# A fused decoder layer on one core: the low part of q made by VectorE from the projection's bank instead of by GpSimd from q's full copy

**Trace summary.** How to read it: one execution, slowest core, us unless ns; L and a number is a source line. 1 busy time by engine, 2 the same in 40 slices (tenths; PEclk the granted TensorE clock), 3 DMA queues, 4 the chain that set the end, 5 groups by cost and what they waited for, 6 DMA issues and landing times. The chain is left out here.

```text
span 1254.8 us, 28530 instructions
## 1 busy us (share of the span) xinstructions
PE 1159.8 (92%) x9365; PEld 919.5 (73%) x9370; DVE 1038.1 (83%) x2335; ACT 868.0 (69%) x1410; POOL 504.8 (40%) x910
## 2 busy tenths in 40 slices
PE   7878999999999999999999999998776899999997
PEld 5466777777777777777777777775433788888886
DVE  5279999999999999999999999996411889899985
ACT  0265788887888877888778888886442577667664
POOL 0534334443344333443334433342111555665652
PEclk9999999999999999999999999999757899999999
DMA  3137676656765567655776557764402132233231
GB/s 108 34 89 166 142 157 135 164 124 155 154 146 145 127 155 150 144 145 129 154 150 146 143 137 155 150 143 110 89 20 93 60 101 84 91 100 98 78 93 43
DMA packets 135740, 150.72 MB, mean 120 GB/s; under 512 B 10112, under 2 KB 115072, under 8 KB 135680
## 3 DMA queue, kind: packets, MB, share of 16 engines
q1 hardware_dynamic: 135680, 149.96, 49.6%
HBM read 89.63 MB, written 60.29 MB: 119 GB/s over the span
## 5 line engine op out<-in xcount | busy, mean ns | idle before, releaser
L909 DVE TENSOR_REDUCE neg_max<-n_pair 128x4 f32<-128x1024 f32 x256 | 311.8, 1218 | 61.6 <-PE n_pair L668 57.3
L745 ACT ACTIVATE probs<-t_pair 128x1024 f32<-128x1024 f32 x256 | 263.0, 1028 | 39.5 <-PE t_pair L686 39.3
L571 PE MATMUL bank<-wf,hT 128*128 128x256 f32 x1152 | 159.4, 288 | 3.6 <-DVE hT L1005 3.4
L571 PEld LDWEIGHTS bank<-wf,hT 128*128 128x128 f32 x1152 | 140.6, 188 | 23.4 <-issue 11.1
L708 PE MATMUL bank<-probs,v_sb 128*32 128x256 f32 x2048 | 144.7, 402 | 0.0
L668 PE MATMUL n_pair<-k_stack,q_stack 48*128 48x256 f32 x1024 | 130.3, 333 | 11.4 <-DVE neg_max L909 11.3
L668 PEld LDWEIGHTS n_pair<-k_stack,q_stack 48*128 48x128 f32 x1024 | 77.5, 187 | 59.2 <-issue 37.2
L686 PE MATMUL t_pair<-q_stack,k_stack 51*128 51x256 f32 x1024 | 108.4, 290 | 12.5 <-ACT probs L745 7.4
L1094 POOL TENSOR_TENSOR o_sb<-q_rows,heads 128x256 f32<-128x256 f32 x64 | 47.2, 738 | 169.2 <-DVE heads L923 169.2
L814 ACT ACTIVATE spec<-bank 128x512 f32<-128x512 f32 x96 | 58.0, 604 | 60.3 <-PE bank L571 60.3
L1027 POOL TENSOR_TENSOR var_eps<-moments,eps_sb 128x2 f32<-128x2 f32 x64 | 12.6, 197 | 209.2 <-DVE moments L878 209.1
(11 more groups left out here) (164 smaller groups left out, 2799.2 us busy)
## 6 DMA issues: line engine op xcount, KB each, us to landing
k_scratch<-k_parts SPq DMA_DIRECT2D x32, 512.0 KB, 2.8
q_scratch<-q_parts SPq DMA_DIRECT2D x32, 512.0 KB, 3.3
k_stack<-k_scratch SPq DMA_DIRECT2D x64, 256.0 KB, 5.2
q_stack<-q_scratch SPq DMA_DIRECT2D x64, 256.0 KB, 6.6
x_sb<-in_x SPq DMA_DIRECT2D x32, 256.0 KB, 3.0
cT<-in_ctx SPq DMA_DIRECT2D x32, 256.0 KB, 3.0
k_stack<-k_scratch SPq DMA_DIRECT2D x64, 128.0 KB, 4.1
q_stack<-q_scratch SPq DMA_DIRECT2D x64, 128.0 KB, 7.2
```

What stands on the lines that cost most here:

```text
L571: last = pe.matmul(bank[:, s * D:(s + 1) * D], left[:, part, c, s * P:(s + 1) * P], right[:, other, c], start=(start and s + c + part + ot ...
L745: act.activation(probs[:, 2 * (j % 4):2 * (j % 4) + 2].rearrange("p h s n -> p (h s n)"), t_pair[:], ACT.Exp, scale=SOFTMAX_SCALE).then_in ...
L909: v.tensor_reduce(neg_max[:, st.slot(off), :, 2 * j:2 * j + 2].rearrange("p s c -> p c s"), n_pair[:].rearrange("p (c s n) -> p c s n", c= ...
```

**Timings so far.**

- median of 3 runs: 1264.74 us (1258.69 to 1266.51)
- the profiled execution: own time, span: 1256.58 us, 1254.8 us
- busy over the span: PE 1159.8 (92%), DVE 1038.1 (83%), ACT 868.0 (69%), POOL 504.8 (40%)
- one step of the loop (VectorE's x1 addition at 499.66 us and again at 525.53 us): 25.87 us
- VectorE idle in 300 to 700 us, waiting for `n_pair`: 17.3 us in 27 waits
- TensorE's granted clock from 100 to 850 us: 1.00

**Reference program.**

```python
x = x + attn(layernorm(x))            # unit-spectrum binding: FFTs, cumsum, unbinding
x = x + xattn(layernorm(x), ctx)      # 16 heads of 16
x = x + ffn(layernorm(x))             # token shift, two gates

# xattn(Q, K):
Qp = Q @ Wq + bq
Kp = K @ Wk + bk
Vp = Kp @ Wv + bv
scores = einsum('bhqd,bhkd->bhqk', Qh, Kh) / sqrt(dh)
Oh = Qh + einsum('bhqk,bhkd->bhqd', softmax(scores), Vh)
O = layernorm(Oh);  O = O + gelu(O @ Wo + bo);  O = layernorm(O)
```

**Patch.** The low part of q is made by VectorE in slot 1, as two operations that read the projection's bank, add the bias and subtract the high part. GpSimd's operation is gone, and with it its wait for the earlier store. The bank now counts as emptied at `q_lo` rather than at `q_hi`, and ScalarE no longer waits for the previous `q_lo` before it writes `qT`.

```diff
         emptied = {...
-                   "proj_q": q_hi, "cumsum": sums_done, ...}
+                   "proj_q": q_lo, "cumsum": sums_done, ...}
...
                     elif name == "proj_q":                      # ScalarE
                         if st.past(1):
                             act.wait_ge(pe_done["turn_q"], st.after(1, 1))
-                        if st.past(1):
-                            act.wait_ge(q_lo, st.after(1, 1))
                         act.wait_ge(pe_done[name], st.after(1))
                         with_bias(qT, bank, w.bq, qT_done)
...
+                    if slot == 1 and st.live(2):                # VectorE
+                        v.wait_ge(q_hi, st.after(2))
+                        lo_part(q_parts, work["proj_q"], w.bq, q_lo)
...
-                    if slot == 0 and st.live(2):                # GpSimd
-                        if st.past(2):
-                            pool.wait_ge(q_out[st.slot(3)], st.dma_after(3))
-                        pool.wait_ge(q_hi, st.after(2))
-                        pool.tensor_tensor(q_parts[:, LO], qT[:], q_parts[:, HI], ALU.subtract).then_inc(q_lo, 1)
```

More of the change, by code:

```diff
@@ L446, in attention @@
                    "turn_o0": heads_done[0], "turn_h2": h2T_lo, "proj_k": k_lo,
-                   "proj_q": q_hi, "cumsum": sums_done, "turn_o1": heads_done[1], "proj_v": v_done}
+                   "proj_q": q_lo, "cumsum": sums_done, "turn_o1": heads_done[1], "proj_v": v_done}
         def ends(a):
```

**After the run.** About level: a run takes 0.38% more time than it did.

The kernel after took 1267.18 us (median of 20 runs, 1259.57 to 1269.02), the kernel before 1260.01 us (median of 20, 1257.63 to 1266.51). The ratio is 1.0038, with a 95% interval of 1.0022 to 1.0055: slower by 0.4%, where no change or a small gain was forecast. The forecast of 1262 us stood against 1264.74 us for the kernel before, so it was a gain of 0.2%.

The account below looks back on a forecast made before the run. TensorE and VectorE together were taken to hold the loop (193.6 and 186.9 of 200 us busy). VectorE's -1.09 + 0.86 = -0.23 us a step was expected not to reach the end: 1262 us, 8 in 10 between 1252 and 1271.

Parts of the forecast that it names:

- VectorE's sum: VectorE per loop step: L935 saves 1.09 us, two new operations add 0.86, so -0.23 us a step, -7 us busy time.
- no gain from it in the middle: Middle of the loop: VectorE reaches the next maximum about 0.15 us sooner and waits that much longer for TensorE.
- none of this should reach the end: From one loop step: low part made by 516.7, GpSimd ended at 516.64, `spec_v` takes the bank only at 517.78.
- The strongest counter-case: Each step: L935 stays 1.5 us, VectorE 0.86 us later, idle absorbs 0.65, `spec_v` waits a little; 0.2-0.3 us, about 1272 us.
- the main argument: Whole loop: VectorE's saving and the later low part don't reach the end; likeliest no change, at most a few microseconds gained.

**Why the prediction was wrong.**

**The main cause.** The kernel after is slower mainly because VectorE makes q's low part later than the bank is wanted while the loop fills. There VectorE comes to the new operations only after g's products and sums, and `spec_v`, the next product on TensorE that takes the bank, waits 1.19, 0.95 and 0.77 us for it in three steps where it had waited 0.23 us and then nothing. With VectorE's x1 addition, done once a step, as the mark, the first three steps take 67.4 us instead of 63.7. With a race between VectorE and GpSimd taken out of both kernels, these steps took 66.4 against 64.3 us and 67.2 against 64.8, and the kernel after was still slower, by 3.2 us in one comparison (1254.6 and 1251.4 us) and 4.4 us in another (1255.8 and 1251.4), while the 27 steps behind took 697.4 to 697.7 us in all four. With GpSimd making the low part again in the five fill steps alone it took 1252.2 us, and these three steps 65.6. The whole loss is 0.38%, about 4.8 us (0.0038 x 1260). The times are medians of 6 to 12 runs whose intervals overlap in part, so these sizes are rough. So 2.1 and 2.4 us are seen in the fill itself; the rest of the 3.2 and 4.4 us isn't located, since the time ahead of these marks and the drain differ by as much between executions.

**Not shown: a part of the clock.** Part of the stretch behind the second wait ran at 1.2 GHz (granted clock 0.69 in 105 to 110 us, against 1.00 before), which may have added to these 3.8 us. The change isn't shown to cause it: with the race out of both kernels the clock of the first three steps was 0.95 with and without the change, and the loss of 2.1 and 2.4 us was there all the same.

**Right: VectorE's sum.** The prediction read the 1.5 us of g's last addition as contention with GpSimd's subtraction, and expected it to fall to 0.42 us, paying for the 0.86 us added. It fell to 0.417 us, and a GpSimd subtraction on other data, at the old place, brought it back to 1.504. The sum was -1.09 + 0.87 us a step, as forecast. The Trainium skill says in "SBUF — State Buffer", under "Who interferes with whom", that a VectorE instruction with two inputs in SBUF contends with a GpSimd instruction that reads SBUF; by that, this trace agrees, with 0.417 us alone and 1.50 beside GpSimd. The new operations read one input from PSUM and ran beside no GpSimd instruction. Of k's 64 operations of the same form 59 did, and each took 0.47 to 0.48 us, so no slowing is seen there.

**Right: no gain from it in the middle.** VectorE's earlier finish became idle time before the next maximum, 0.81 us instead of 0.65. Without the race, the 27 steps of the middle take the same time with and without the change (697.4 and 697.6 us, 697.5 and 697.7).

**Wrong: "none of this should reach the end".** The prediction read in one middle step that `spec_v` takes the bank only at 517.78 us, 1.1 us after the low part is made, and carried that slack to every step. In the middle, score matmuls and attention work of older batches stand on TensorE between the projection and `spec_v`, which starts 2.63 us after the high part is ready. In the fill much of that work doesn't exist yet: there `spec_v` started 0.05, 1.26 and 0.71 us after the high part, and the low part came 0.96, 2.50 and 1.53 us after it. The release was the term to check, since the change moved it from the high part to the low part; the fill's timeline of the kernel before has it. The prediction put this wait at nothing, and it measured 2.9 us in all against 0.2 before.

**Not foreseen: a race elsewhere.** Both kernels lose about 0.5 to 0.6 us in each step where GpSimd's scaling of `unit_q` gets ahead of VectorE's second `h_sb` operation (`h_sb` 1.98 instead of 1.00 us). The profile of the kernel before has 7 such steps of 27, those of the kernel after 14 and 10, and one of a variant that makes only the first batch's low part earlier 22. One more wait, by which GpSimd starts its scaling only after `h_sb`, takes the race away; it brought the kernel before from 1259.2 to 1251.4 us, and in a second comparison from 1264.6 to 1251.4, which is more than the whole change cost. That the change makes the race go wrong more often is likely by these counts, but not shown: there is only one profile of the kernel before, and an execution of the kernel after with fewer losses (10 long steps) took longer (1264.3 us) than one with more (14 long, 1259.6 us), with 3.8 us more behind the last mark, 1.4 in the last marked step and 1.1 ahead of the first. By the same counts the first profiles of the two kernels, taken with the race, differ by 4.6 us in the 27 steps.

**The strongest counter-case was the wrong one.** It feared that g's addition would stay at 1.5 us in every step, and that this would cost 0.2 to 0.3 us a step. With a GpSimd subtraction put back and the race out, g's addition took 1.5 us, and the 27 steps of the middle grew by 0.08 us each: VectorE's idle time for the scores in 300 to 700 us fell from 23.6 to 10.7 us and so absorbed most. That kernel lost 3.3 us in all, of which 3.0 show in the first three steps, where the waits for the bank grew to 1.2, 1.2 and 1.9 us. The counter-case did name a wait of `spec_v` for the bank, but in every step and not in the fill. The measured time lay inside the range given, but the upper part of that range came from this counter-case, and the main argument had the loss at nothing.

**What to carry to other kernels.**

When a change lets a buffer go later, read its next user in the fill and the drain too: slack seen in a steady step can be the work of other batches, and is missing where the pipeline isn't full. Where two engines contend in every step, look at the spread of durations of the same line (the second `h_sb` operation took 0.40 or 1.42 us in the full loop, nothing between) before a small change is judged: a wait that fixes the order was worth more here than the change. A kernel with such a race has steps of two lengths, and a small difference between two profiles of it can be a count of them (4.6 us here in 27 steps, with 7 and 14 long ones).

**What the runs showed of the hardware.**

- Which of VectorE and GpSimd waits in their meeting isn't told by the start times of the records: with starts equal within 10 ns, counted from the step's x1 addition, VectorE's second `h_sb` operation took 0.40 us in some steps and 1.42 us in others of the same execution. In both cases VectorE's record begins first, by 0.09 to 0.10 us.
- When VectorE loses, its operation takes 1.0 us longer, beside a GpSimd instruction of 1.17 us; when GpSimd loses, its instruction takes 0.17 us longer (1.34 instead of 1.17), beside an operation of 0.40 us.
- A wait of TensorE of 0.95 us near 106 us, in a stretch that already had gaps, was followed by part of the next 5 us at 1.2 GHz (clock 0.69); the fill of the kernel before has such a stretch as well, without that wait. In the full loop, between 136 and 850 us, TensorE waited 27 times for GpSimd's `bound`, up to 1.3 us at once, and the clock stayed at 1.00.
